# A graph network layer on one core: a node pair's statistics one step ahead, x in three buffers, POOL's additions after its gathers, and filler matmuls in the head

## The chip, the cores and the metric

One Trainium2 chip, one of its cores. The metric is the device time of one execution in microseconds (us), lower is better. The kernel before takes 1025.0 us (median of 3 runs, 1024.7 to 1025.88).

## The reference, cut to what matters

The nodes are normalised and rectified, `h = relu(layernorm(x))` with x 50000 x 128 in f32. The call is `gnn(objects=h, relations=edge_attr_128, senders=src, receivers=dst)`, with 25000 edges sorted by dst:

```python
rel_inputs  = concatenate([h[src], h[dst], edge_attr_128], -1)      # 25000 x 384
rel_effects = relu(rel_inputs @ re_w1 + re_b1) @ re_w2 + re_b2      # hidden 256, out 128
agg         = segment_sum(rel_effects, dst, 50000)
out         = x + (relu(concatenate([h, agg], -1) @ ea_w1 + ea_b1) @ ea_w2 + ea_b2)
```

Everything is f32; the kernel splits the operands of the first layers into a high and a low fp32r part and adds three products.

## The kernel before, in words

Edges are taken in 49 groups of 512 (e = 0 to 48), nodes in 49 pairs (j = 0 to 48) of tiles of 512, r = 1 and r = 2. `run` (L223) writes the same order out for every engine: edge steps for e = 0, 1, 2 (FIRST = 3), then `enter`, then 46 joint steps (e = 3 to 48 with pair j = e - 3), then 3 pair steps (j = 46 to 48). Each engine has its own `edge_step`, `joint_step` and `pair_step`; within it, instructions are issued in the order written. A second branch (`fast` false), for edges that don't lie near enough to their nodes, isn't taken with these inputs.

One joint step, by engine:

- SP (L326) loads the windows of edge results for pair j+1 (`win`, L280, 8 transfers), `ea_in` of e+2, x of pair j+2 (`load_x`, L258, two buffers), and stores `rel_row` (L266) and the results (L297).
- POOL (L429): `set_dst` (L375), the first 4 of 8 gathers of group e+2 (`gather`, L365), the addition `low_ea(e+1)` (L388, waits for ACT's `ea_hi`), the addition `keep_x(2, j)` (L381: xb = x + bias), the other 4 gathers, and `keep_x(1, j+1)`. `xb` has one buffer for each r, so an addition waits for the result that read the one before (L380).
- DVE (L908): statistics of edges e+1 and of pair j+1 (`bn_stats`, L712 and L717), totals, squares and spreads (L727 to L739), the result of tile 2 of pair j-1 (L789), `invert` (reciprocal L744, then `shift`, L746, both operands in SBUF), `normalise_edges(e+1)` (h, L755), the one-hot matrices `hot` of both tiles (`mark`, L795, both operands in SBUF), the low parts (`lo`, L768, L773, L762), the edge results (L781) and the results of tile 1 (L789).
- ACT (L659): `high_ea` (L598), `hidden` (L616: the bias and relu out of the two PSUM banks `l1_ps`), `deviations` (sqrt, L592), `normalise(1, j+1)` (h, L624) in pieces between the hidden calls, the high parts (L607, L609, L603), and `normalise(2, j+1)`.
- PE (L554): `layer1` of edges, tile 1 and tile 2, both halves c of the hidden layer (L505, L510), then `turn_nodes(1)` (L466), `sum_window(1)` (L474), `turn_edges` (L458), `layer2` of edges and of tile 1 (L520), `turn_nodes(2)`, `sum_window(2)`, `layer2` of tile 2.

`layer1(r, n, turn, c)` can't begin before ACT has emptied bank c of the tile before (L493), by

```python
wait(pe, hid_set, C * (turn - 1) + c + 1 if turn > 0 else 0)
```

and ACT's `normalise(1, j+1)`, which stands ahead of `hidden(1, ..., 0)` in ACT's order (L669), waits for the `shift` of this same step. In the head DVE works through `compare_rows`, `split_weights(0)`, `low_ea(0)`, `find_starts`, `decide`, a cast of dst and `split_weights(1)` before `prepare(0)` (L872 to L882). In `edge_step` (L884) the inverse of group e+1 comes after the results of group e.

## Time and profile before

| what | value |
|---|---|
| median of 3 runs | 1025.0 us (1024.7 to 1025.88) |
| the profiled execution | 1026.14 us |
| its span in the trace | 1024.3 us |
| PE busy | 937.8 us (92%) |
| DVE busy | 776.6 us (76%) |
| POOL busy | 593.0 us (58%) |
| ACT busy | 555.0 us (54%) |
| DMA, mean rate | 129 GB/s |

The span is what the trace covers; the profiled execution's own time is 1.8 us above it, and 1.1 us above the median. Times in the rows count from the span's start.

### The profile page before, as it was taken

How to read it: one execution, taken by the hardware profiler on the slowest of the kernel's cores; microseconds unless marked ns; L12 is line 12 of the kernel's file. 1: busy time of each engine (PE TensorE's matmuls, PEld its weight loads, DVE VectorE, ACT ScalarE, POOL GpSimd, SP SyncE). 2: the span in 40 equal slices, each digit the busy share in tenths (PEclk: the TensorE clock that was granted, in tenths of full speed). 3: DMA queues.
4: the chain of work that ended last, by engine and by line, in shares of the span. 5: the costliest groups of instructions: out<-in, count | busy, mean ns of one | idle time of the engine just before them, and what ended most of it. 6: DMA issues, size and time to landing. Idle time of an engine off the chain costs nothing.

```text
span 1024.3 us, 19955 instructions
## 1 busy us (share of the span) xinstructions
PE 937.8 (92%) x5994; PEld 824.5 (80%) x5994; DVE 776.6 (76%) x2062; ACT 555.0 (54%) x1083; POOL 593.0 (58%) x601
## 2 busy tenths in 40 slices
PE   1769999999999999999999999999999999999997
PEld 1558788788878878878887887888888788888886
DVE  5657778877877887787787788778778877877753
ACT  1235555565565556556555555655655565565554
POOL 7754656655664665666566566556646656665211
PEclk9979999999999999999999999999999999999999
DMA  5233544444453444445445444444544444454342
GB/s 167 75 83 94 154 127 128 126 153 127 125 162 120 132 132 143 128 130 159 125 125 152 128 129 128 152 125 129 161 117 131 134 143 127 130 160 125 87 126 74
DMA packets 114100, 132.51 MB, mean 129 GB/s; under 512 B 17984, under 2 KB 70080, under 8 KB 113984
## 3 DMA queue, kind: packets, MB, share of 16 engines
q1 hardware_dynamic: 101440, 105.43, 33.7%
q0 software_dynamic: 12544, 25.72, 10.1%
q8 instruction: 51, 0.84, 0.3%
q14 instruction: 65, 0.53, 0.2%
HBM read 92.07 MB, written 39.00 MB: 128 GB/s over the span
## 4 chain that ended last, share of the span: by engine, by line
PE 55%; DVE 35%; ACT 6%; issue 3%; DMA 1%; SPq 0%; ACTq 0%; DVEq 0%
PE l_ps L520 18%; PE l_ps L505 13%; DVE shift L746 11%; PE agg_ps L474 9%; DVE st L712 7%; DVE st L717 7%; PE l_ps L510 6%; PE edge_ps L458 4%; PE node_ps L466 4%; ACT hid L616 3%; DVE res L789 3%; DVE lo L773 3%; ACT hi L609 3%; DVE total L727 1%; DVE square L733 1%
## 5 line engine op out<-in xcount | busy, mean ns | idle before, releaser
L381 POOL TENSOR_TENSOR xb<-xin,b2n 128x512 f32<-128x512 f32 x98 | 126.4, 1291 | 295.7 <-DVE res L789 295.7
L365 POOL DMA_INDIRECT gath<-in_x,src_all x196 | 212.8, 1086 | 50.1 <-issue 32.3
L365 POOL DMA_INDIRECT gath<-in_x,dst_all x196 | 186.9, 954 | 61.3 <-issue 61.3
L624 ACT ACTIVATE h<-xin,shift,rs 128x128 f32<-128x128 f32 x392 | 170.2, 487 | 82.6 <-DVE shift L746 82.6
L505 PE MATMUL l_ps<-hi,w1n_hi 128*128 128x512 f32 x392 | 158.7, 405 | 44.5 <-ACT hid L616 44.5
L520 PE MATMUL l_ps<-w2n,hid 128*128 128x128 f32 x1568 | 191.0, 275 | 0.0
L520 PEld LDWEIGHTS l_ps<-w2n,hid 128*128 128x128 f32 x1568 | 183.0, 192 | 0.1
L768 DVE SCALAR_TENSOR_TENSOR lo<-node_ps,hi 128x512 fp32r<-128x512 f32 x98 | 67.7, 691 | 117.8 <-ACT hi L607 117.8
L616 ACT ACTIVATE hid<-l_ps,b1n 128x512 f32<-128x512 f32 x196 | 133.2, 680 | 39.1 <-PE l_ps L510 38.0
L505 PE MATMUL l_ps<-hi,w1n_lo 128*128 128x512 f32 x392 | 153.2, 391 | 0.0
L616 ACT ACTIVATE hid<-l_ps,b1e 128x512 f32<-128x512 f32 x98 | 67.6, 689 | 154.2 <-PE l_ps L510 154.2
L505 PEld LDWEIGHTS l_ps<-hi,w1n_hi 128*128 128x128 f32 x392 | 73.5, 187 | 81.5 <-ACT hid L616 64.0
L510 PE MATMUL l_ps<-lo,w1n_hi 128*128 128x512 f32 x392 | 121.7, 392 | 0.0
L755 DVE TENSOR_SCALAR h<-gath,rs,shift 128x128 f32<-128x128 f32 x392 | 113.9, 364 | 1.8
L746 DVE SCALAR_TENSOR_TENSOR shift<-total,rs 128x16 f32<-128x16 f32 (+1 forms) x52 | 111.7, 2147 | 1.8
L789 DVE TENSOR_TENSOR res<-l_ps,xb 128x512 f32<-128x512 f32 x98 | 67.7, 691 | 56.3 <-PE l_ps L520 56.2
L474 PE MATMUL agg_ps<-hot,win 128*128 128x128 f32 x784 | 105.6, 279 | 1.7 <-DVE hot L795 1.7
L474 PEld LDWEIGHTS agg_ps<-hot,win 128*128 128x128 f32 x784 | 96.9, 195 | 2.5 <-issue 2.5
L520 PE MATMUL l_ps<-w2e,hid 128*128 128x128 f32 x784 | 95.9, 276 | 2.3 <-ACT hid L616 2.3
L607 ACT ACTIVATE hi<-node_ps 128x512 fp32r<-128x512 f32 x98 | 58.1, 593 | 66.9 <-PE node_ps L466 66.9
L520 PEld LDWEIGHTS l_ps<-w2e,hid 128*128 128x128 f32 x784 | 91.4, 192 | 3.6 <-ACT hid L616 3.6
L510 PEld LDWEIGHTS l_ps<-lo,w1n_hi 128*128 128x128 f32 x392 | 73.6, 188 | 16.0
(92 smaller groups left out, 1481.8 us busy)
## 6 DMA issues: line engine op xcount, KB each, us to landing
win<-rel_rows SPq DMA_DIRECT2D x392, 66.0 KB
xin<-in_x_tiles SPq DMA_DIRECT2D x98, 256.0 KB, 4.4
out<-res SPq DMA_DIRECT2D x98, 256.0 KB, 2.3
rel_rows<-rel_row SPq DMA_DIRECT2D x49, 264.0 KB, 2.1
ea_in<-in_ea_t SPq DMA_DIRECT2D x49, 256.0 KB, 3.4
gath<-in_x,src_all POOLq DMA_INDIRECT x196, 3.6
gath<-in_x,dst_all POOLq DMA_INDIRECT x196, 3.2
w1e<-in_L_gnn_re_w SPq DMA_DIRECT2D x1, 384.0 KB
```

The costliest lines, as they stand in the source:

```text
L365: nc.gpsimd.indirect_dma_start(gath[b][:, s, k, :], None, x, bass.IndirectOffsetOnAxis(ap=idx[:, e * T + k:e * T + k + 1], axis=0)).then_i ...
L381: nc.gpsimd.tensor_tensor(xb[r][:, :, :], xin[r][j % 2][:, :, :], b2[1][:, :].unsqueeze(1).to_broadcast([P, T, D]), ALU.add).then_inc(xb_s ...
L474: last = nc.tensor.matmul(agg_ps[:, k * P:(k + 1) * P], win[r][:, k, 0:D], hot[r][:, k, :], start=True, stop=True)
L505: nc.tensor.matmul(l1_ps[c][:, :], part[:, q, c * P:(c + 1) * P], high, start=(i == 0 and part is w1hi[w]), stop=False)
L510: last = nc.tensor.matmul(l1_ps[c][:, :], w1hi[w][:, q, c * P:(c + 1) * P], low, start=False, stop=(i == len(srcs) - 1))
L520: last = nc.tensor.matmul(l2_ps[turn % 2][:, k * P:(k + 1) * P], hid[r][:, c, k * P:(k + 1) * P], w[:, c, :], start=(c == 0), stop=(c == C ...
L616: nc.scalar.activation(hid[r][:, c, :], l1_ps[c][:, :], ACT.Relu, bias=b[:, c:c + 1]).then_inc(hid_set, 1)
L624: last = nc.scalar.activation(h[r][:, k, :], xin[r][j % 2][:, k, :], ACT.Identity, bias=shift[:, b:b + 1], scale=rs[:, b:b + 1])
L712: last = nc.vector.bn_stats(st[:, t, :], gath[e % 2][:, t % 2, t // 2, :])
L746: nc.vector.scalar_tensor_tensor(out=shift[:, at], in0=total[:, at, 0], scalar=-0.5, in1=rs[:, at], op0=ALU.mult, op1=ALU.mult).then_inc(s ...
L755: last = nc.vector.tensor_scalar(h[0][:, s * T + k, :], gath[e % 2][:, s, k, :], rs[:, t:t + 1], shift[:, t:t + 1], ALU.mult, ALU.add)
L789: nc.vector.tensor_tensor(res[r][:, :, :], tiled(l2_ps[turn % 2]), xb[r][:, :, :], ALU.add).then_inc(results, 1)
```

## The change

A pair's statistics move a step ahead: in the joint step of edge group e and pair j DVE now takes the statistics of pair j+2, not j+1, and in the edge steps of e = 1 and 2 those of pairs 0 and 1. `rs` and `shift` get two buffers, x three buffers for each tile, `xb` two. ACT's `normalise` of both tiles of pair j+1 moves to the front of the step, ahead of and between the hidden calls, and `high_ea` from the front to behind `hidden(1, ..., 0)`. POOL issues all 8 gathers together, then `low_ea` and both `keep_x`. DVE makes the second one-hot matrix later. In the head, POOL writes its constants ahead of the first gathers, ACT runs one Sqrt at the start, DVE plans and prepares in another order and inverts group e+1 before the results of group e, and PE runs matmuls of the identity into `node_ps` (14 before the first transposes, 6 after each of the first three second layers).

The diff, without the assertion and the declarations of `root`, the extra buffers and their semaphores:

```diff
+        def pair_of(n):
+            j = n - FIRST + 1
+            return j if 0 <= j < NJ else None
+
         def stats_turn(j, fast):
-            if fast or j == 0:
-                return j + FIRST
-            return EG + j - 1
+            if fast or j < 2:
+                return j + FIRST - 1
+            return EG + j - 2
...
             def load_x(r, j):
-                wait(sp, normed[r], (j - 1) * T)
-                wait(sp, xb_set[r], j - 1)
+                wait(sp, normed[r], (j - 2) * T)
+                wait(sp, xb_set[r], j - 2)
...
-            for r in (1, 2):
-                load_x(r, 1)
+            for j in (1, 2):
+                for r in (1, 2):
+                    load_x(r, j)
...
-                    if j + 2 < NJ:
-                        load_x(r, j + 2)
+                    if j + 3 < NJ:
+                        load_x(r, j + 3)
...
             def keep_x(r, j, fast):
-                pool.wait_ge(x_loaded[r][j % 2], 16 * (j // 2 + 1))
-                if j > 0:
-                    pool.wait_ge(results, node_turn(r, j - 1, fast) + 1)
+                pool.wait_ge(x_loaded[r][j % 3], 16 * (j // 3 + 1))
+                if j > 1:
+                    pool.wait_ge(results, node_turn(r, j - 2, fast) + 1)
...
-            pool.wait_ge(idx_loaded, 32)
-            gather(0)
-            nc.gpsimd.iota(node_no[:, :], pattern=[[1, G]], base=0, channel_multiplier=0,
-                           allow_small_or_imprecise_dtypes=True).then_inc(consts, 1)
...
+            nc.gpsimd.iota(node_no[:, :], pattern=[[1, G]], base=0, channel_multiplier=0,
+                           allow_small_or_imprecise_dtypes=True).then_inc(consts, 1)
+            pool.wait_ge(idx_loaded, 32)
+            gather(0)
             gather(1)
             def edge_step(e, last, fast):
                 set_dst(e)
+                if e + 2 < EG:
+                    gather(e + 2)
                 if last:
                     pool.wait_ge(loaded[1], LOADS)
                     for r in (1, 2):
                         keep_x(r, 0, fast)
-                if FIRST <= e + 1 < EG:
+                if FIRST < e + 1 < EG:
                     low_ea(e + 1)
-                if e + 2 < EG:
-                    gather(e + 2)
             def joint_step(e, j):
                 set_dst(e)
                 if e + 2 < EG:
-                    gather(e + 2, range(0, 2))
+                    gather(e + 2)
                 if e + 1 < EG:
                     low_ea(e + 1)
-                if j > 0:
-                    keep_x(2, j, True)
-                if e + 2 < EG:
-                    gather(e + 2, range(2, T))
                 if j + 1 < NJ:
-                    keep_x(1, j + 1, True)
+                    for r in (1, 2):
+                        keep_x(r, j + 1, True)
...
+            def keep_busy(count):
+                for _ in range(count):
+                    nc.tensor.matmul(node_ps[:, 0:P], ident[:, :], ident[:, :], start=True, stop=True)
...
+            pe.wait_ge(ctrl_set, 1)
+            keep_busy(14)
             turn_edges(0)
...
                 layer2(0, turn)
+                if e < FIRST:
+                    keep_busy(6)
                 if e + 1 < EG:
                     turn_edges(e + 1)
...
+            act.wait_ge(consts, 7)
+            nc.scalar.activation(root[:, :], eps[:, :], ACT.Sqrt)
             high_ea(0, True)
...
             def joint_step(e, j):
+                if more:
+                    normalise(1, j + 1, True)
+                hidden(0, turn, 0, before_edge(e, True))
+                if more:
+                    normalise(2, j + 1, True, range(0, 2))
+                deviations(e + 1, some(e + 1, EG), pair_of(e + 1))
+                hidden(0, turn, 1, before_edge(e, True))
+                if more:
+                    normalise(2, j + 1, True, range(2, T))
+                hidden(1, turn + 1, 0, before_node(1, j, True))
                 if e + 1 < EG:
                     high_ea(e + 1, True)
-                hidden(0, turn, 0, before_edge(e, True))
-                if more:
-                    deviations(e + 1, slice(0 if e + 1 < EG else 2 * T, ST))
-                hidden(0, turn, 1, before_edge(e, True))
-                if more:
-                    normalise(1, j + 1, True, range(0, 1))
-                hidden(1, turn + 1, 0, before_node(1, j, True))
-                if more:
-                    normalise(1, j + 1, True, range(1, 3))
                 hidden(1, turn + 1, 1, before_node(1, j, True))
-                if more:
-                    normalise(1, j + 1, True, range(3, T))
                 hidden(2, turn + 2, 0, before_node(2, j, True))
                 hidden(2, turn + 2, 1, before_node(2, j, True))
                 if more:
...
-                    normalise(2, j + 1, True)
                     high_nodes(2, j + 1, True)
             def pair_step(j, fast):
                 if more:
-                    deviations(stats_turn(j + 1, fast), slice(2 * T, ST))
+                    normalise(1, j + 1, fast)
+                if j + 2 < NJ:
+                    deviations(stats_turn(j + 2, fast), None, j + 2)
                 hidden(1, turn, 0, before_node(1, j, fast))
                 hidden(1, turn, 1, before_node(1, j, fast))
                 if more:
-                    normalise(1, j + 1, fast)
+                    normalise(2, j + 1, fast)
...
             compare_rows()
+            find_starts()
             split_weights(0)
             low_ea(0)
-            find_starts()
             decide()
+            prepare(0, 0, None)
+            normalise_edges(0, range(T))
+            low_edges(0)
             dve.wait_ge(idx_loaded, 32)
             nc.vector.tensor_copy(dst_f[:, :], dst_all[:, :]).then_inc(dst_cast, 1)
             split_weights(1)
-            prepare(0, 0, None)
-            normalise_edges(0, range(T))
-            low_edges(0)
             def edge_step(e, last, fast):
                 if e + 1 < EG:
-                    what = (e + 1, e + 1, 0 if last else None)
-                    if e + 1 < FIRST:
+                    what = (e + 1, e + 1, pair_of(e + 1) if e + 1 <= FIRST else None)
+                    if e + 1 <= FIRST:
                         low_ea(e + 1)
-                    statistics(*what)
-                    totals(*what)
-                    squares(*what)
-                    spreads(*what)
+                    prepare(*what)
+                    normalise_edges(e + 1, range(0, 2))
                 edge_results(e, fast)
                 if e + 1 < EG:
-                    invert(*what)
-                    normalise_edges(e + 1, range(T))
+                    normalise_edges(e + 1, range(2, T))
                     low_edges(e + 1)
             def joint_step(e, j):
-                what = (e + 1, some(e + 1, EG), some(j + 1, NJ))
+                what = (e + 1, some(e + 1, EG), pair_of(e + 1))
...
-                for r in (1, 2):
-                    if more:
-                        mark(r, j + 1)
                 if more:
+                    mark(1, j + 1)
                     low_nodes(1, j + 1)
                 if e + 1 < EG:
                     low_edges(e + 1)
                 edge_results(e, True)
+                if more:
+                    mark(2, j + 1)
                 node_results(1, j, True)
...
             def pair_step(j, fast):
-                if more:
-                    prepare(stats_turn(j + 1, fast), None, j + 1)
+                if j + 2 < NJ:
+                    prepare(stats_turn(j + 2, fast), None, j + 2)
```

## Rows read from the trace of the kernel before

**Rows 1.** The page, part 1: busy time, share and instructions of each engine

```profile
PE 937.8 (92%) x5994; PEld 824.5 (80%) x5994; DVE 776.6 (76%) x2062; ACT 555.0 (54%) x1083; POOL 593.0 (58%) x601
```

**Rows 2.** Waits, 100 to 960 us: total us, times, longest

```profile
ACT h L624 <- DVE shift L746: 82.6, 44, 2.6
...
PE l_ps L505 <- ACT hid L616: 44.5, 43, 1.7
```

**Rows 3.** The page, part 4: the chain that ended last, by line

```profile
PE l_ps L520 18%; PE l_ps L505 13%; DVE shift L746 11%; PE agg_ps L474 9%; DVE st L712 7%; DVE st L717 7%; PE l_ps L510 6%; PE edge_ps L458 4%; PE node_ps L466 4%; ACT hid L616 3%; DVE res L789 3%; DVE lo L773 3%; ACT hi L609 3%; DVE total L727 1%; DVE square L733 1%
```

**Rows 4.** Timeline of one joint step: start, us, engine, line, operation, [idle before]

```profile
506.91 1.64 ACT L624 ACTIVATE h<-xin,shift,rs 128x128 f32<-128x128 f32 x4
...
510.35 1.28 POOL L381 TENSOR_TENSOR xb<-xin,b2n 128x512 f32<-128x512 f32 x1 [5.39 <-DVE res L789]
...
510.57 0.69 DVE L768 SCALAR_TENSOR_TENSOR lo<-node_ps,hi 128x512 fp32r<-128x512 f32 x1 [0.38 <-ACT hi L607]
...
512.35 0.48 PE L505 MATMUL l_ps<-ea_hi,w1e_hi 128*128 128x512 f32 x1
...
516.67 1.30 POOL L388 TENSOR_TENSOR ea_lo<-ea_in,ea_hi 128x512 fp32r<-128x512 f32 x1
516.74 0.69 ACT L616 ACTIVATE hid<-l_ps,b1e 128x512 f32<-128x512 f32 x1 [0.40 <-PE l_ps L510]
...
516.82 2.44 DVE L746 SCALAR_TENSOR_TENSOR shift<-total,rs 128x16 f32<-128x16 f32 x1
...
517.92 1.29 POOL L381 TENSOR_TENSOR xb<-xin,b2n 128x512 f32<-128x512 f32 x1
...
518.80 0.61 PE L510 MATMUL l_ps<-lo,w1n_hi 128*128 128x512 f32 x2
...
519.30 2.38 DVE L755 TENSOR_SCALAR h<-gath,rs,shift 128x128 f32<-128x128 f32 x8
...
519.70 0.67 ACT L616 ACTIVATE hid<-l_ps,b1n 128x512 f32<-128x512 f32 x1
...
520.42 0.50 PE L505 MATMUL l_ps<-hi,w1n_hi 128*128 128x512 f32 x1 [1.00 <-ACT hid L616]
...
521.37 1.28 DVE L795 SCALAR_TENSOR_TENSOR hot<-node_no,win 128x512 f32<-128x512 f32 x2
```

**Rows 5.** Timeline, PE: where joint steps e = 4, e = 48 and pair steps 46, 48 begin

```profile
96.59 0.48 PE L505 MATMUL l_ps<-ea_hi,w1e_hi 128*128 128x512 f32 x1
...
966.45 0.48 PE L505 MATMUL l_ps<-ea_hi,w1e_hi 128*128 128x512 f32 x1
...
984.00 0.48 PE L505 MATMUL l_ps<-hi,w1n_hi 128*128 128x512 f32 x1
...
1010.63 0.48 PE L505 MATMUL l_ps<-hi,w1n_hi 128*128 128x512 f32 x1
```

**Rows 6.** Timeline of a pair step: an addition of POOL and a mark of DVE

```profile
987.71 1.28 POOL L381 TENSOR_TENSOR xb<-xin,b2n 128x512 f32<-128x512 f32 x1 [4.43 <-DVE res L789]
...
988.44 1.10 DVE L795 SCALAR_TENSOR_TENSOR hot<-node_no,win 128x512 f32<-128x512 f32 x1 [0.88 <-DMA win<-rel_rows]
```

**Rows 7.** The page, parts 5 and 6: the gathers, busy and mean ns, us to landing

```profile
L365 POOL DMA_INDIRECT gath<-in_x,src_all x196 | 212.8, 1086 | 50.1 <-issue 32.3
L365 POOL DMA_INDIRECT gath<-in_x,dst_all x196 | 186.9, 954 | 61.3 <-issue 61.3
...
gath<-in_x,dst_all POOLq DMA_INDIRECT x196, 3.2
```

**Rows 8.** Timeline of the head: first h, last transposes of group 3, first joint step

```profile
24.69 2.14 DVE L755 TENSOR_SCALAR h<-gath,rs,shift 128x128 f32<-128x128 f32 x8
...
67.22 0.44 PE L458 MATMUL edge_ps<-ident,h 128*128 128x128 f32 x2 [0.20 <-DVE h L755]
...
77.03 0.77 PE L505 MATMUL l_ps<-ea_hi,w1e_hi 128*128 128x512 f32 x1
```

**Rows 9.** Busy time by stretch, 70 to 75 us, with the granted clock (PEclk)

```profile
70.00:75.00 5.00, 3.79 (x16) 3.24 (x16) 1.99 (x4) 3.51 (x8) 1.96 (x2) 0.50 0.24 54
```

More of the change, by code:

```diff
@@ L61, in gnn_program @@
         eps = sb("eps", [P, 1])
+        root = sb("root", [P, 1])
         node_no = sb("node_no", [P, G])
@@ L104, in gnn_program @@
         sd = sb("sd", [P, ST])
-        rs = sb("rs", [P, ST])
-        shift = sb("shift", [P, ST])
+        rs = [sb(f"rs{b}", [P, ST]) for b in range(2)]
+        shift = [sb(f"shift{b}", [P, ST]) for b in range(2)]
         hi = [sb(f"hi{r}", [P, parts[r], G], F32R) for r in range(3)]
@@ L111, in gnn_program @@
         hid = [sb(f"hid{r}", [P, C, G]) for r in range(3)]
-        xin = [None] + [[sb(f"xin{r}{b}", [P, T, D]) for b in range(2)] for r in (1, 2)]
-        xb = [None] + [sb(f"xb{r}", [P, T, D]) for r in (1, 2)]
+        xin = [None] + [[sb(f"xin{r}{b}", [P, T, D]) for b in range(3)] for r in (1, 2)]
+        xb = [None] + [[sb(f"xb{r}{b}", [P, T, D]) for b in range(2)] for r in (1, 2)]
         win = [None] + [sb(f"win{r}", [P, T, ROW]) for r in (1, 2)]
@@ L166, in gnn_program @@
         win_used = [None] + [sem(f"win_used{r}") for r in (1, 2)]
-        x_loaded = [None] + [[sem(f"x_loaded{r}{b}") for b in range(2)] for r in (1, 2)]
+        x_loaded = [None] + [[sem(f"x_loaded{r}{b}") for b in range(3)] for r in (1, 2)]
         xb_set = [None] + [sem(f"xb_set{r}") for r in (1, 2)]
@@ L218, in picked, with span @@
             return bank[0:NT, (q % 2) * (RUN + 1):(q % 2 + 1) * (RUN + 1)]
+        def span(e, j):
+            return slice(0 if e is not None else 2 * T, ST if j is not None else 2 * T)
         def some(k, count):
@@ L589, in _, with deviations @@
         def _(act):
-            def deviations(n, at):
+            def deviations(n, e, j):
+                at = span(e, j)
                 act.wait_ge(spread_set, n + 1)
@@ L623, in normalise @@
                     b = blocks(r).start + k
-                    last = nc.scalar.activation(h[r][:, k, :], xin[r][j % 2][:, k, :], ACT.Identity,
-                                                bias=shift[:, b:b + 1], scale=rs[:, b:b + 1])
+                    last = nc.scalar.activation(h[r][:, k, :], xin[r][j % 3][:, k, :], ACT.Identity,
+                                                bias=shift[j % 2][:, b:b + 1], scale=rs[j % 2][:, b:b + 1])
                 if T - 1 in ks:
@@ L647, in edge_step @@
                 if e + 1 < EG:
-                    deviations(e + 1, slice(0, ST if last else 2 * T))
+                    deviations(e + 1, e + 1, pair_of(e + 1) if e + 1 <= FIRST else None)
                     high_edges(e + 1)
@@ L697, in pair_step @@
                 if more:
[L698 to L700 removed]
+                    for r in (1, 2):
+                        high_nodes(r, j + 1, fast)
             run(act, edge_step, enter, joint_step, pair_step)
@@ L714, in statistics @@
                     for r in (1, 2):
-                        dve.wait_ge(x_loaded[r][j % 2], 16 * (j // 2 + 1))
+                        dve.wait_ge(x_loaded[r][j % 3], 16 * (j // 3 + 1))
                         for k in range(T):
-                            last = nc.vector.bn_stats(st[:, blocks(r).start + k, :], xin[r][j % 2][:, k, :])
+                            last = nc.vector.bn_stats(st[:, blocks(r).start + k, :], xin[r][j % 3][:, k, :])
                 last.then_inc(stats, 1)
-            def span(e, j):
-                return slice(0 if e is not None else 2 * T, ST if j is not None else 2 * T)
             def totals(n, e, j):
@@ L742, in invert @@
                 at = span(e, j)
+                b = (j if e is None else e) % 2
                 dve.wait_ge(deviation, n + 1)
-                nc.vector.reciprocal(rs[:, at], sd[:, at]).then_inc(inverse, 1)
+                nc.vector.reciprocal(rs[b][:, at], sd[:, at]).then_inc(inverse, 1)
                 dve.wait_ge(inverse, n + 1)
-                nc.vector.scalar_tensor_tensor(out=shift[:, at], in0=total[:, at, 0], scalar=-0.5, in1=rs[:, at],
+                nc.vector.scalar_tensor_tensor(out=shift[b][:, at], in0=total[:, at, 0], scalar=-0.5, in1=rs[b][:, at],
                                                op0=ALU.mult, op1=ALU.mult).then_inc(shift_set, 1)
@@ L754, in normalise_edges @@
                         t = 2 * k + s
-                        last = nc.vector.tensor_scalar(h[0][:, s * T + k, :], gath[e % 2][:, s, k, :], rs[:, t:t + 1],
-                                                       shift[:, t:t + 1], ALU.mult, ALU.add)
+                        last = nc.vector.tensor_scalar(h[0][:, s * T + k, :], gath[e % 2][:, s, k, :], rs[e % 2][:, t:t + 1],
+                                                       shift[e % 2][:, t:t + 1], ALU.mult, ALU.add)
                     last.then_inc(normed[0], 1)
```

27 lines of the change are left out of this document (11 added, 16 removed).

## The prediction

> **What bounds the kernel now.** I read the page's busy shares first: PE is busy 92% of the span, no other engine over 76% [rows 1]. So PE is the bound except where it waits, and the reader should look for what it waits for. The waits from 100 to 960 us give one answer: PE's first-layer matmuls waited 43 times for ACT's hidden activation, 44.5 us in all, and ACT's normalising waited 44 times, 82.6 us, for DVE's `shift` [rows 2]. The chain has `shift` on it with 11% of the span, an instruction over 128x16 numbers [rows 3].
>
> The timeline of one joint step shows why. POOL adds `ea_lo` from 516.67 and, with no gap, `xb` from 517.92 to 519.21. DVE's `shift` begins at 516.82 and ends at 519.26, when the second addition does: 2.44 us [rows 4]. Only then comes a piece of h on ACT, then hidden(1, c=0) at 519.70, then PE at 520.42. PE's last matmuls before it were the pair at 518.80; a pair takes 0.46 to the next start, so PE could have gone on at 519.26. The gap is 1.16 us.
>
> What the step is worth without it can be read off too. Steps e = 4 to 47 take (966.45 - 96.59) / 44 = 19.77 us each. Step e = 48 has no such gap; it takes 984.00 - 966.45 = 17.55 us [rows 5] and lacks only the 8 edge transposes, which I put at 0.11 us each, 0.89 in all (two take 0.44 with their tail at 67.22, [rows 8]). So a step without the gap is 18.44 us, 1.33 less than now: the gap plus some 0.17 by which matmuls run slower just after it.
>
> **The change, part by part.** Times within a step are counted from PE's first matmul of it (512.35 in the rows), t = 0.
>
> *Statistics a step ahead.* ACT's normalising of pair j+1 needs nothing of this step, so hidden(1, c=0) no longer stands behind `shift`. ACT now: four pieces of h, 1.64 us [rows 4], from t = -1.0; hidden(0, 0) at 2.35, when its bank is done; two pieces and the square root to about 4.0; hidden(0, 1) at t = 4.39 as now (516.74); two pieces of h, 0.8, to 5.73 (a hidden call lets the next instruction start 0.57 after it); hidden(1, 0) at 5.75, when PE's bank is done, to 6.45. PE wants it at 519.26 - 512.35 = 6.91, and its weight load a quarter of a microsecond before. Met, by 0.2 to 0.45. DVE's work is the same, 16 `bn_stats` and the small operations: no cost. x of pair j+3 is loaded at the same place of SP's queue, one step earlier than it is used, its waits long met; nothing on SP is queued behind a new wait. The third buffers cost no time beyond two more loads in the head.
>
> *POOL's order.* After the 8 gathers POOL waits for ACT's `ea_hi`, now behind hidden(1, 0): t = 6.32 to 6.94, so the additions begin at about t = 7.05, three in a row, 3 x 1.29 = 3.9 us, then `set_dst` and the gathers. A pair of gathers costs (1.09 + 0.26) + (0.95 + 0.31) = 2.61 us [rows 7], four pairs 10.4. They would end near t = 3.5 of the next step, so POOL is in time, and `shift`, at t = 4.47, meets no addition. The two `xb` buffers let both additions run without waiting for this step's results.
>
> What is late next? The marks also read two SBUF operands. In a pair step an addition ran from 987.71 to 988.99 and a mark that began at 988.44 took 1.10 us in place of 0.64 (two take 1.28), ending 0.55 after the addition [rows 6]: the mark waits too. So who comes first at t = 7 decides. DVE: `shift` from 4.47 in 0.2, h in 2.07 (519.30 to 521.37) [rows 4], mark(1) at t = 6.74. POOL is ready at 7.05. DVE wins by 0.3; POOL's additions then run from 7.4 to 11.3, beside `lo`, which reads PSUM and one SBUF operand and isn't slowed (0.69 us at 510.57 inside an addition). Mark(2) comes at t = 13.8, beside gathers only, and the sum needs it at 15.8. I take the contest as won: cost nought, bounded above by the rival below.
>
> [...]
>
> *Joint steps:* 44 x 1.33 = 58.5 us. At e = 3 PE has no such gap, so nothing there.
>
> *The head.* Joint steps begin at 77.03 now [rows 8]. DVE's order removes from the path to the first h: a cast and a weight split (about 1.2), the wait of `find_starts` behind the first split (about 1.5), and the table load at the first square root (1.3, now run while ACT is idle): first h 4.0 us earlier, at 20.7 (24.69). PE starts its 14 filler matmuls when the plan is decided, at about 17.5. Each is two passes of 128 columns, 0.44 us at half pace, 6.2 in all, or about 5 if the clock rises on the way, so the first transposes come at 22.6, not 21.2. From there the bound is POOL's gathers, which leave no gap: the cast of dst now stands behind DVE's low parts of group 0, so gathers of group 2 start at about 26.2, those of group 3 at 36.6, and their last one starts at 45.7 and lands 3.2 later [rows 7], at 48.9. DVE then needs the statistics of its last edges and of pair 1 (1.9), the small operations with root and `shift` (1.5), half of h (1.0), the edge results (0.6), the rest (1.0): transposes end near 55.2, against 67.66 [rows 8]. Computing the inverse before the results hides in that. POOL's two `xb` additions come after the gathers of group 4, at 56.6 to 59.2, across mark(1) of pair 0: about 1.0 late. [...] Joint steps begin at 65.6: 11.4 us. Bounds: 6, if the fillers and gathers all run late; 14, if PE keeps its clock through `enter`.
>
> *The tail.* Two pair steps take 1010.63 - 984.00 = 26.6 us [rows 5]; a joint step without its edge part (18.44 less 4.2, 0.9 and 1.8) would be 11.6 each. The square root still stands ahead of the first hidden call, and mark(2) behind the results of tile 1, so I take 1 of the 3 us.
>
> **Sum.** 58.5 + 11.4 + 1 = 70.9. The profiled execution took 1026.1, so 955.2; it stands 1.1 above the median, of which I let half count: 955.
>
> **Rivals.**
>
> *A, POOL wins the port.* If `ea_hi` ends 0.3 us earlier than I work out, or DVE's h are that much later, the additions start before mark(1), and it waits for all three, as `shift` waits for two now. It then ends at 7.05 + 3.9 + 0.64 = t = 11.6. PE wants it when its window sum begins, at t = 10.1, so the gap is 1.5, and with the slow matmuls after it, 1.7: a step of 20.15, 0.4 longer than now. 44 x 0.4 = 17, less 12.4 of head and tail: 1025 + 5 = 1030, slower. For it: a margin of 0.3 us, built from some ten durations, and a mark seen blocked. Against: both sides are tied to PE's same clock, and the durations hardly scatter. It decides at the moment when POOL's first addition begins ahead of the mark. If only each fourth step is lost, 11 x 1.7 = 19 us: 974.
>
> *B, ACT is late.* hidden(1, 0) has 0.2 to 0.45 us to spare behind pieces of h; if it slips by 0.3 past that, PE waits each step and loses 0.3 to 0.5 with the slow start: 13 to 22 us: 968 to 977. For it: ACT's order is tighter there than before; against: the bank is done only as ACT gets free.
>
> *C, the head gives little.* Fillers at half pace and gathers that land late eat most of it: 6 in place of 11.4: 961.
>
> *D, it doesn't do what it says.* The port isn't why `shift` is long, and it stays 2.4 us at its new place. PE is free of it anyway, since ACT no longer waits for it in the step, but the mark comes at t = 9.0 to 9.7, still ahead of 10.1: 955 to 960. It speaks against a large loss by this way.
>
> **The numbers.** Forecast (with C and D inside it): 0.70, range of its own 948 to 966. Steps partly lost, B or a part of A: 0.18. A in full: 0.08. Something that gives the same time: 0.02; slower in another way: 0.02. The predicted time is 955. The low end, 946, is a step of PE's own 18.44 with head and tail at their bests (14 and 3) and a little more. The high end, 980, takes in B and each fourth step lost. What is left out is A and its like, and a tail of B. A measurement tells apart about 0.2% (2 us). Faster 0.89, within 0.2% 0.02, slower 0.09.
>
> **What would show it.** Right: `shift` at 0.17 us in every joint step; no wait of PE's first layer for ACT in 100 to 900 us; steps of 18.4 to 18.5; POOL's wait now for ACT's `ea_hi`, not for DVE's results; marks at 0.68; joint steps beginning near 65 us. Wrong: marks of 3 to 4 us and a wait of the window sum for `hot` (A); PE waiting for hidden activations by tenths of a microsecond (B); gathers awaited in the head beyond 49 us (C); `shift` still long with no addition beside it (D).

## The result, and the profile after

The changed kernel takes 968.76 us (median of 4 runs, 968.49 to 972.73) against 1025.44 beside it: a ratio of 0.946 [0.943, 0.948]. Forecast were 955 and a range of 946 to 980. The profiled execution took 968.67, with a span of 966.9, 57.4 less than before.

The page of the changed kernel, parts 1, 4 and 5 (busy time; the chain; the gathers), against [rows 1, 3, 7]:

```profile
PE 938.2 (97%) x6058; PEld 834.2 (86%) x6058; DVE 674.7 (70%) x2057; ACT 553.1 (57%) x1082; POOL 577.2 (60%) x600
...
PE 93%; DVE 4%; issue 1%; ACT 1%; DMA 0%; POOL 0%; SPq 0%; DVEq 0%; POOLq 0%
...
L374 POOL DMA_INDIRECT gath<-in_x,dst_all x196 | 193.6, 988 | 59.9 <-issue 59.9
L374 POOL DMA_INDIRECT gath<-in_x,src_all x196 | 188.1, 960 | 52.2 <-issue 45.8
```

`shift` was 11% of the chain and is gone from it; what holds the end is now PE's own work. DVE's busy time fell by 102 us although it does the same work: it had been counted busy while it was held (`shift` alone 44 times, by some 2.3 us each). The waits of 100 to 900 us, against [rows 2], have no row of PE at all, and POOL now waits for ACT's `ea_hi`:

```profile
POOL ea_lo L397 <- ACT ea_hi L612: 209.5, 43, 14.7
DVE lo L780 <- ACT hi L621: 179.8, 85, 3.9
ACT hid L630 <- PE l_ps L519: 165.2, 215, 1.8
```

One joint step in the timeline, against [rows 4]; PE's first matmul, t = 0, is the second row:

```profile
308.06 1.64 ACT L638 ACTIVATE h<-xin,shift,rs 128x128 f32<-128x128 f32 x4
...
309.07 0.48 PE L514 MATMUL l_ps<-ea_hi,w1e_hi 128*128 128x512 f32 x1
...
313.55 0.17 DVE L758 SCALAR_TENSOR_TENSOR shift<-total,rs 128x16 f32<-128x16 f32 x1
...
313.76 2.15 DVE L767 TENSOR_SCALAR h<-gath,rs,shift 128x128 f32<-128x128 f32 x8
...
314.98 0.69 ACT L630 ACTIVATE hid<-l_ps,b1n 128x512 f32<-128x512 f32 x1
...
315.56 0.62 ACT L612 ACTIVATE ea_hi<-ea_in 128x512 fp32r<-128x512 f32 x1
...
315.82 0.68 DVE L807 SCALAR_TENSOR_TENSOR hot<-node_no,win 128x512 f32<-128x512 f32 x1
...
316.26 1.39 POOL L397 TENSOR_TENSOR ea_lo<-ea_in,ea_hi 128x512 fp32r<-128x512 f32 x1 [4.64 <-ACT ea_hi L612]
...
317.61 2.54 POOL L390 TENSOR_TENSOR xb<-xin,b2n 128x512 f32<-128x512 f32 x2
...
323.86 0.68 DVE L807 SCALAR_TENSOR_TENSOR hot<-node_no,win 128x512 f32<-128x512 f32 x1
```

`shift` takes 0.17 us with nothing of POOL's beside it, the mark begins at t = 6.75 and is 0.44 us ahead of POOL's first addition, and the addition is 0.1 us longer for it. Mark(2) begins at t = 14.8, 1.0 later than forecast, and still ends 0.6 us ahead of its sum. The starts of joint steps e = 3, 4, 48 and of the first pair step, in PE's timeline, against [rows 5, 8]:

```profile
64.73 0.48 PE L514 MATMUL l_ps<-ea_hi,w1e_hi 128*128 128x512 f32 x1
...
84.28 0.48 PE L514 MATMUL l_ps<-ea_hi,w1e_hi 128*128 128x512 f32 x1
...
908.53 0.48 PE L514 MATMUL l_ps<-ea_hi,w1e_hi 128*128 128x512 f32 x1
...
926.39 0.48 PE L514 MATMUL l_ps<-hi,w1n_hi 128*128 128x512 f32 x1
```

From these the span's 57.4 us come apart: the head 77.03 - 64.73 = 12.3; the 44 steps 44 x (19.77 - (908.53 - 84.28) / 44) = 44 x (19.77 - 18.733) = 45.6; step e = 3 nothing; step e = 48 17.86 in place of 17.55, -0.3; from the first pair step to the end 40.5 in place of 40.3, -0.2.

The head, in the timelines of PE, DVE and POOL, against [rows 8]:

```profile
17.29 5.28 PE L459 MATMUL node_ps<-ident 128*128 128x128 f32 x28 [1.97 <-DVE ctrl L870]
22.41 1.04 PE L467 MATMUL edge_ps<-ident,h 128*128 128x128 f32 x8
...
55.39 0.44 PE L467 MATMUL edge_ps<-ident,h 128*128 128x128 f32 x2 [0.30 <-DVE h L767]
...
56.56 2.50 POOL L390 TENSOR_TENSOR xb<-xin,b2n 128x512 f32<-128x512 f32 x2
...
57.70 1.91 DVE L807 SCALAR_TENSOR_TENSOR hot<-node_no,win 128x512 f32<-128x512 f32 x1
...
58.62 0.90 PE L475 MATMUL node_ps<-ident,h 128*128 128x128 f32 x4 [2.79 <-ACT h L638]
```

So the places came as forecast, and a step is 0.29 us longer than forecast without any engine waiting for another. That was the question for the runs.

### The profile page after: what moved, and what is told of

It reads as the page before. It is cut to its first block, busy times and chain, and to the rows that moved or that the text cites. A ratio compares the mean times of both kernels' runs of the same rounds, so it can differ in the third digit from the quotient of the medians.

```text
span 966.9 us, 20070 instructions
## 1 busy us (share of the span) xinstructions
PE 938.2 (97%) x6058; PEld 834.2 (86%) x6058; DVE 674.7 (70%) x2057; ACT 553.1 (57%) x1082; POOL 577.2 (60%) x600
## 4 chain that ended last, share of the span: by engine, by line
PE 93%; DVE 4%; issue 1%; ACT 1%; DMA 0%; POOL 0%; SPq 0%; DVEq 0%; POOLq 0%
PE l_ps L514 32%; PE l_ps L529 27%; PE l_ps L519 16%; PE agg_ps L483 9%; PE edge_ps L467 4%; PE node_ps L475 4%; PE node_ps L459 1%; DVE h L767 1%; DVE st L726 1%; DVE st L731 0%; DVE hot L807 0%; DVE lo L774 0%; DMA gath<-in_x,dst_all 0%; DMA drow_i<-in_dst_rows 0%; POOL gath L374 0%
## 5 line engine op out<-in xcount | busy, mean ns | idle before, releaser
L374 POOL DMA_INDIRECT gath<-in_x,dst_all x196 | 193.6, 988 | 59.9 <-issue 59.9
L374 POOL DMA_INDIRECT gath<-in_x,src_all x196 | 188.1, 960 | 52.2 <-issue 45.8
L397 POOL TENSOR_TENSOR ea_lo<-ea_in,ea_hi 128x512 fp32r<-128x512 f32 x45 | 63.1, 1401 | 217.0 <-ACT ea_hi L612 217.0
L630 ACT ACTIVATE hid<-l_ps,b1n 128x512 f32<-128x512 f32 x196 | 135.3, 690 | 81.9 <-PE l_ps L519 81.7
L638 ACT ACTIVATE h<-xin,shift,rs 128x128 f32<-128x128 f32 x392 | 165.0, 483 | 0.0
L514 PE MATMUL l_ps<-hi,w1n_hi 128*128 128x512 f32 x392 | 155.8, 398 | 0.6 <-ACT hid L630 0.6
L514 PE MATMUL l_ps<-hi,w1n_lo 128*128 128x512 f32 x392 | 155.4, 396 | 0.0
L767 DVE TENSOR_SCALAR h<-gath,rs,shift 128x128 f32<-128x128 f32 x392 | 105.7, 344 | 1.8
L514 PEld LDWEIGHTS l_ps<-hi,w1n_lo 128*128 128x128 f32 x392 | 73.9, 189 | 17.4
```

Source lines behind the costliest of these rows:

```text
L374: nc.gpsimd.indirect_dma_start(gath[b][:, s, k, :], None, x, bass.IndirectOffsetOnAxis(ap=idx[:, e * T + k:e * T + k + 1], axis=0)).then_i ...
L397: nc.gpsimd.tensor_tensor(ea_lo[e % 2][:, :], ea_in[e % 2][:, :], ea_hi[e % 2][:, :].bitcast(F32), ALU.subtract).then_inc(ea_lo_set, 1)
L514: nc.tensor.matmul(l1_ps[c][:, :], part[:, q, c * P:(c + 1) * P], high, start=(i == 0 and part is w1hi[w]), stop=False)
L630: nc.scalar.activation(hid[r][:, c, :], l1_ps[c][:, :], ACT.Relu, bias=b[:, c:c + 1]).then_inc(hid_set, 1)
L638: last = nc.scalar.activation(h[r][:, k, :], xin[r][j % 3][:, k, :], ACT.Identity, bias=shift[j % 2][:, b:b + 1], scale=rs[j % 2][:, b:b + 1])
L767: last = nc.vector.tensor_scalar(h[0][:, s * T + k, :], gath[e % 2][:, s, k, :], rs[e % 2][:, t:t + 1], shift[e % 2][:, t:t + 1], ALU.mult ...
```

## The experiments

Each time is a median beside runs of the kernel before on the same chip (1024.8 to 1025.7 throughout). An address below is where a tensor begins in a partition, in bytes, read from the program that each run's kernel.py builds; the traces hold no addresses. The change declares `root` and second buffers for `rs` and `shift` ahead of the high and low parts, and `hi0`, at 79232 before, begins at 79392: 160 further, of which `root` makes 32 and the two buffers 64 each.

**Where the operands lie, first look.** A matmul of 512 columns starts every 0.227 us before and every 0.234 us after. The weights and the work are the same; the places of the moving operands (`hi`, `lo`, `ea_hi`, `ea_lo`, 128x512 in each matmul's row, beside weights of 128x128) aren't. Theory L says that these set the pace.

```diff
 e1, on the kernel after:           e2, on the kernel before:
-  root = sb("root", [P, 1])       +  root = sb("root", [P, 1])   # unused
   ...
+  root = sb("root", [P, 1])
```

In e1 `root` is the last tensor, and `hi0` begins at 79360. In e2 an unused one is put ahead, and `hi0` begins at 79264. 79232 and 79360 are multiples of 64, 79392 is 32 past one.

> The kernel after, with the one-element tensor of the first Sqrt placed behind all others in SBUF, so that the first layer's operands (hi, lo, ea_hi, ea_lo) start at multiples of 64 bytes again, as in the kernel before, and not 32 bytes past one. No instruction changes. In the kernel after, a joint step has no wait of PE and takes 18.73 us, not the 18.44 that I worked out, because its 42 matmuls of 512 columns follow each other every 0.234 us, not every 0.2275. Theory L (the operands' place in SBUF sets the pace): the pace goes back to 0.2275, a joint step takes 18.44, and the whole 46 x 0.29 = 13 us less, 955 to 957. Rival G (the pace is that of a PE that never idles, or of the traffic beside it): 0.234, 18.73 and 968.8, no change.

> The kernel before, with an unused one-element tensor put behind eps, which moves all later tensors of SBUF by 32 bytes and changes nothing else. Theory L: every 512-column matmul goes to 0.234; joint step e = 48, which has no wait, goes from 17.55 to 17.85; of the others only the part of PE's work that lies on the chain (12 such matmuls) shows, so 19.77 becomes about 19.85, and the whole 1028 to 1031. Rival G: nothing moves, 1025.

e1: 965.11 us, 0.942 [0.940, 0.945], steps of 18.65. e2: 1026.72, 1.0016 [1.0006, 1.0025]: steps of 19.78, hardly longer, since PE waits there in any case, but the matmuls that follow no wait now start every 0.233 us, and step e = 48, which has no wait of PE, takes 17.83 in place of 17.55 (17.85 expected). The 1028 to 1031 expected for the whole weren't reached: the steps lost 0.01 us and not 0.08, and joint steps began 0.9 us earlier (76.11, 77.03). The pace moves with the place in both directions. In e1 it moved by a quarter of what was looked for, because 79360 isn't the place of before either.

**The same places as before.** On the kernel after, `rs1`, `shift1` and `root` are declared last, so that every operand of the first layers lies where it lay before.

```diff
-  rs = [sb(f"rs{b}", [P, ST]) for b in range(2)]
-  shift = [sb(f"shift{b}", [P, ST]) for b in range(2)]
+  rs = [sb("rs0", [P, ST])]
+  shift = [sb("shift0", [P, ST])]
   ...
+  rs.append(sb("rs1", [P, ST]))
+  shift.append(sb("shift1", [P, ST]))
+  root = sb("root", [P, 1])
```

> The kernel after, with the Sqrt's element and the second buffers of rs and shift placed behind the other tensors, so that every operand of the first layer stands at the very address of the kernel before. e1, which only restored multiples of 64 bytes, brought the pace from 0.234 to 0.232 and the step from 18.73 to 18.65. Theory L2 (the rest is the place too: an address modulo 128 or 256 bytes): 0.227, a step of 18.44, 955 to 957 us. Rival G (the rest is that of a PE that never waits in a step): 0.232, 18.65, 965.

956.1 us (954.75 to 956.57, 5 runs), 0.932 [0.931, 0.933], steps of 18.44: the forecast's step and its time. Then two kernels on this one move tensors by 128 bytes, with unused tensors between:

```diff
+  gap_a = sb("gap_a", [P, 32])    # e9 alone, ahead of hi, lo, ea_hi, ea_lo
   ...
+  gap_b = sb("gap_b", [P, 32])    # e9 and e10, behind ea_lo
```

> The kernel of e6 with hi, lo, ea_hi and ea_lo, the moving operands of the first layer, 128 bytes further in SBUF (an unused tensor of 128 bytes ahead of them), and all tensors behind them 256 bytes further (one more of 128 behind them). Theory M (it is the moving operands' start modulo 256 bytes that sets the pace: 128 in the kernel before and e6, 0 in e1, 32 in the kernel after): 0.2265 goes to 0.231, the step from 18.44 to 18.65, 965 us. Rival R (it is another tensor behind them, hid, xin, hot or win, modulo 256 bytes): the step stays 18.44, 956.

> The kernel of e6 with only the tensors behind ea_lo moved by 128 bytes. Theory M: nothing moves, a step of 18.44, 956 us. Rival R: the pace and the step are e1's, 0.231 and 18.65, 965.

e9 (the four operands by 128, the rest by 256): 967.07 us, 0.943 [0.941, 0.945], steps of 18.65. e10 (only the rest, by 128): 955.92, 0.934 [0.932, 0.936], steps of 18.44. So it is the place of these four (Theory M), not of what lies behind them. (Of e9's 4 runs two took 965 and two 969; more on that under the head.) The groups of PE's 512-column matmuls between 100 and 900 us, first e6, then e9, then after (count, busy us and mean ns of one):

```profile
L516 PE MATMUL l_ps<-hi,w1n_hi 128*128 128x512 f32 x344 | 133.8, 389 | 0.0
```

```profile
L518 PE MATMUL l_ps<-hi,w1n_hi 128*128 128x512 f32 x344 | 135.0, 393 | 0.0
```

```profile
L514 PE MATMUL l_ps<-hi,w1n_hi 128*128 128x512 f32 x344 | 136.4, 396 | 0.0
```

Same matmuls, same granted clock (1.00 in 100 to 900 us in all three), no wait: 389, 393, 396 ns. Put together, by where `hi0` begins (starts are the mean time from one matmul to the next over the steps between 100 and 900 us, in steps or parts of steps without a wait):

| `hi0` begins at (modulo 256) | kernels | starts, us | joint step, us |
|---|---|---|---|
| 79232 (128) | before, e3, e6, e10 | 0.227 | 18.44 (before 19.77 with its wait) |
| 79360 (0) | e1, e9 | 0.232 | 18.65 |
| 79264 (160) | e2 | 0.233 | 19.78, with the wait |
| 79392 (32) | after, e8 | 0.234 | 18.73 |

The 42 such matmuls of a step make 42 x 0.0071 = 0.30 us (0.2343 less 0.2272), against 18.73 - 18.44 = 0.29 for the step. Two things the table doesn't show. No kernel moved the operands by a whole 256 bytes, so that the period is 256, and not 512 or more, is a guess. And only the move by 128 bytes was tried on the four alone (e9, e10); the moves by 32 (e2, and e1 against after) took along all that is declared behind `eps`.

**POOL's order alone.** Does the gain of the steps hang on the statistics a step ahead? In e3 the kernel before gets POOL's order of the joint steps and nothing else.

```diff
-                    gather(e + 2, range(0, 2))
+                    gather(e + 2)
                 low_ea(e + 1); keep_x(2, j, True)
-                if e + 2 < EG:
-                    gather(e + 2, range(2, T))
```

> The kernel before, with one part of the change alone: POOL issues the 8 gathers of a joint step together and then its three additions. Statistics, buffers, ACT, DVE, PE, the head and all places in SBUF stay as before. Theory P (the gap was the shared path of POOL's additions and DVE's shift, and moving the additions alone removes it): shift takes 0.17 us, PE's gap of 1.16 us goes, a joint step takes 18.4 to 18.7, and the whole 1025 - 44 x 1.1 to 1.3 = 967 to 977. Rival S (only the statistics a step ahead can take shift off PE's path, since ACT's pieces of h still stand ahead of hidden(1, 0)): most of the gap stays, 19.3 or more, over 1000. The pace of its 512-column matmuls also speaks on the open 0.2 us of a step: 0.227 if the tensors' places set it, 0.232 if a step without a gap does.

966.49 us, 0.943 [0.941, 0.944], steps of 18.444. In 100 to 900 us PE waits for nobody and ACT waits once, 0.7 us, for `shift`, whose median is 174 ns. The additions have moved onto the second mark, and in 26 of the joint steps it waits for both; in 17 it is done before the first begins. (The third addition, `xb` of tile 1, comes later by itself, since it waits for the result that read the one buffer.) The timeline of e3, in a step of the first kind:

```profile
417.81 3.58 DVE L793 SCALAR_TENSOR_TENSOR hot<-node_no,win 128x512 f32<-128x512 f32 x1 [1.58 <-DMA win<-rel_rows]
...
418.32 1.28 POOL L388 TENSOR_TENSOR ea_lo<-ea_in,ea_hi 128x512 fp32r<-128x512 f32 x1
...
419.55 1.28 POOL L381 TENSOR_TENSOR xb<-xin,b2n 128x512 f32<-128x512 f32 x1
...
421.31 0.68 DVE L766 SCALAR_TENSOR_TENSOR lo<-node_ps,hi 128x512 fp32r<-128x512 f32 x1
```

3.58 us in place of 0.68, and no PE time is lost: DVE has room there. The mark's row begins 0.5 us ahead of the first addition, and it is still the mark that waits. The whole gain of the joint steps, 44 x (19.77 - 18.444) = 58.3 us, is three lines of POOL's order.

**The rival A on purpose.** How much would it have cost if POOL had come first? Three kernels start the additions earlier. All put `high_ea` at the front of ACT's step and stand on e1 (compare with its 18.65); POOL waits for one more thing, each for a different one:

```diff
             def joint_step(e, j):
                 gather(e + 2)
+                pool.wait_ge(hid_set, C * edge_turn(e, True) + 3)   # e4: hidden(1, 0)
+                pool.wait_ge(normed[0], T * (e + 1) + 3)            # e7: third quarter of h
+                pool.wait_ge(hid_set, C * edge_turn(e, True) + 2)   # e5: hidden(0, 1)
                 low_ea(e + 1)
```

> The kernel of e1 (after, operands at 64-byte multiples) with rival A of the prediction brought about: ACT makes ea_hi at the front of the step, and POOL waits, before its three additions, for hidden(1, 0) to end (t = 6.45) in place of ea_hi, so that the additions begin at about t = 6.55, ahead of mark(1) at t = 6.75. If the price of rival A is right, mark(1) waits for all three and takes some 4.2 us in place of 0.68, ending at t = 11.0, the window sum of tile 1 waits for it by 0.9 to 1.0 us, and a joint step takes 1.0 to 1.2 us more than in e1: 1000 to 1008 us. Rival: DVE gets in between two additions, or ahead of them, and the step is that of e1, 955 to 958.

> The kernel of e4, but POOL's additions wait for the third quarter of DVE's h in place of hidden(1, 0), and so begin at about t = 6.3 to 6.4, with two h and mark(1) still to come (e4's first addition had its row 0.13 us ahead of the mark and still came second). If rival A's price is right, the mark waits for three additions, to about t = 10.1 to 10.3, and is done at 10.8 to 11.0; the window sum of tile 1 (t = 10.3) waits 0.6 to 0.9 us, the step becomes 19.3 to 19.6 and the whole 992 to 1006. Rival: DVE again comes first and the step is e4's, 18.65 and 966.

> As e4, but POOL waits for hidden(0, 1) to end (t = 5.08), so that its three additions begin at t = 5.15, in the middle of the eight h of DVE (t = 4.7 to 6.8), and end at 9.0. [...] Rival N (h is not held up, only the mark is): h end at 6.8 as now, mark(1) waits until 9.0 and ends at 9.65, ahead of the 10.1 at which PE wants it: the step of e1, 955 to 958.

e4 took 966.76 us (steps of 18.65), e7 965.97 (18.65), e5 985.64, 0.961 [0.959, 0.962] (19.08). Their timelines, e4, e7, e5:

```profile
413.19 1.96 POOL L397 TENSOR_TENSOR ea_lo<-ea_in,ea_hi 128x512 fp32r<-128x512 f32 x1 [4.06 <-ACT hid L631]
...
413.32 0.68 DVE L808 SCALAR_TENSOR_TENSOR hot<-node_no,win 128x512 f32<-128x512 f32 x1
```

```profile
405.93 3.12 DVE L768 TENSOR_SCALAR h<-gath,rs,shift 128x128 f32<-128x128 f32 x8
...
407.64 1.33 POOL L397 TENSOR_TENSOR ea_lo<-ea_in,ea_hi 128x512 fp32r<-128x512 f32 x1 [3.84 <-DVE h L768]
...
408.93 2.98 POOL L390 TENSOR_TENSOR xb<-xin,b2n 128x512 f32<-128x512 f32 x2
...
408.97 1.80 DVE L808 SCALAR_TENSOR_TENSOR hot<-node_no,win 128x512 f32<-128x512 f32 x1
```

```profile
415.45 5.17 DVE L768 TENSOR_SCALAR h<-gath,rs,shift 128x128 f32<-128x128 f32 x8
...
415.99 1.29 POOL L397 TENSOR_TENSOR ea_lo<-ea_in,ea_hi 128x512 fp32r<-128x512 f32 x1 [5.18 <-ACT hid L631]
...
417.24 2.53 POOL L390 TENSOR_TENSOR xb<-xin,b2n 128x512 f32<-128x512 f32 x2
...
420.54 0.68 DVE L808 SCALAR_TENSOR_TENSOR hot<-node_no,win 128x512 f32<-128x512 f32 x1
```

In e4 the addition's row begins 0.13 us ahead of the mark, and it is the addition that is long (1.96 for 1.3): the mark takes 0.68 to 0.69 in every step from 100 to 900 us, so e4 doesn't test A's price. In e7, which does (marks of 1.79 to 1.80 in the same stretch), the step of 19.3 to 19.6 us expected didn't come. The eight h take 3.12 us, 2.14 in e4, and end at 409.05, 0.08 after the first addition; the mark takes 1.80 beside the two `xb` additions, 1.1 more than in e4: held for one addition and not three. DVE is done at 410.77, 0.6 us before PE loads the sum's first weights (411.40). In e5 the eight h, 2.15 us elsewhere, take 5.17 while three additions run beside them; the marks come late, and the window sum waits 42 times for `hot`, 0.2 us at the most. The step grows by 0.42, of which those waits are 0.18; the rest isn't assigned. That additions hold up h, for which the author put e5 at 1004 to 1010 us, is right in kind, and far too large in size: eight h took 5.17 us (e5) and 3.12 (e7) beside additions and 2.15 without.

**The head.** e8 is the kernel after without its 32 filler matmuls.

```diff
             pe.wait_ge(ctrl_set, 1)
-            keep_busy(14)
...
-                if e < FIRST:
-                    keep_busy(6)
```

> The kernel after without any filler matmul in the head (14 and 3 x 6 left out; nothing of the computation is). Theory Q (the head is bound by POOL's gathers, and the fillers only keep PE's clock): the first transposes come at 21.2, not 22.4, but the first group's 18 first-layer matmuls run at half pace for some 4 us, so DVE's cast of dst, which starts the gathers of group 2, comes within 0.5 us of now; joint steps begin at 64.7 plus 0 to 1.5, and the whole is 968 to 971. Rival F (the fillers give the head its speed): PE runs at half pace in groups 1 and 2 too, each some 2 to 4 us longer, joint steps begin at 68 to 72, 972 to 976.

969.77 us, 0.947 [0.945, 0.949], joint steps from 65.88 where after has 64.73: 1.0 to 1.2 us, inside Theory Q's 0 to 1.5 and well below Rival F's 3 and more. The size is rough, since e6 and e10 have the same instructions in the head, and their joint steps begin at 66.16 and 64.95. The windows of 10 to 25 and 55 to 66 us (PE, PEld, DVE, ACT, POOL busy; granted clock; DMA share; GB/s), of after and then of e8:

```profile
10.00:25.00 15.00, 8.68 (x48) 7.44 (x49) 12.64 (x48) 1.82 (x4) 10.67 (x11) 1.00 0.65 203
...
55.00:66.00 11.00, 6.40 (x33) 5.22 (x33) 6.39 (x9) 6.81 (x16) 9.11 (x10) 0.84 0.36 94
```

```profile
10.00:25.00 15.00, 5.17 (x19) 3.16 (x20) 12.78 (x47) 1.90 (x4) 10.67 (x11) 0.62 0.59 202
...
55.00:66.00 11.00, 6.66 (x29) 5.48 (x29) 6.37 (x9) 5.82 (x13) 9.29 (x10) 0.63 0.36 101
```

The clock is 1.00 against 0.62 while the first transposes are awaited, and 0.84 against 0.63 around `enter`. Most of the head's 12.3 us aren't the fillers'.

**Is the rest of the change needed?** e12 is e3 with the head's edits (POOL's constants and gathers first, the early square root, DVE's order, the fillers) and `root` last: two x buffers, and statistics in the step before, as in the kernel before.

> The kernel before with POOL's order in the joint steps and with the head's part of the change (POOL's gathers ahead of the copy, the square root's table early, the order of VectorE's work, the fillers), the operands at the addresses of before; x stays in two buffers and the statistics of a pair stay in the step before it. Theory E (the change's statistics a step ahead and its third buffers bring nothing here, the head's gain comes from the rest): joint steps begin at 62 to 66 us, steps of 18.44, 953 to 957 us. Rival (the head's gain hangs on the statistics standing ready a step earlier): joint steps begin at 68 us or later, or the first of them are longer than 19, and the time is 958 to 966. By the run with POOL's order alone (966.5, joint steps from 77) less a head of 11 to 12 us Theory E gives 955.

958.52 us (958.31 to 959.44, 5 runs), 0.935 [0.934, 0.936]: steps of 18.444, joint steps from 67.16. Neither side had it: the joint steps are Theory E's, the start and the time lie between the two or with the rival, and the reason is neither's. (The bound of 19 for the first step was badly put: it takes 19.93, but 19.46 in e6, too.) e12 kept `ea_lo` of e = 3 on POOL (the change gives it to DVE), and so has three additions in a row where the first mark comes. The timelines of POOL, DVE and PE:

```profile
56.95 2.50 POOL L382 TENSOR_TENSOR xb<-xin,b2n 128x512 f32<-128x512 f32 x2
...
59.40 1.26 POOL L389 TENSOR_TENSOR ea_lo<-ea_in,ea_hi 128x512 fp32r<-128x512 f32 x1
```

```profile
57.37 3.85 DVE L803 SCALAR_TENSOR_TENSOR hot<-node_no,win 128x512 f32<-128x512 f32 x1
```

```profile
61.28 2.08 PE L477 MATMUL agg_ps<-hot,win 128*128 128x128 f32 x8 [2.36 <-DVE hot L803]
```

This is rival A's picture, once: a mark of 3.85 us behind additions, and 2.36 us of PE. Against e6 (956.1) e12 is 2.4 us longer, and that holds the statistics ahead, the third buffers and this `ea_lo` together.

The end of the head is decided by what of DVE's the two `xb` additions meet. In the profiled runs of e9 and e4 they hold four h (4.04 us for 1.1 in e9), and joint steps begin at 68.99 and 68.68; in after, e1, e7, e8 and e10 they hold the first mark (1.9 us for 0.68), and joint steps begin at 64.5 to 65.9. Those two runs, 969.5 and 970.1, were the longest of their kernels; the others of e4 took 965.4 to 967.0. A gap of about 4 us between runs of one kernel stands in seven of the ten kernels with this head or nearly this head (after: three at 968.5 to 968.9, one at 972.7) and in none of before, e3 and e12. So what the additions meet seems to change from run to run; only one run of each kernel has a trace, so this is argued, not shown. Differences of a few us between heads say little about an edit.

**A try at a better version.** e11, on e6: the two `xb` additions of pair 0 go from the head into the first joint step, ACT normalises pair 0 earlier, DVE makes both marks first in `enter`, and in the pair steps mark(2) comes ahead of the results.

```diff
+                if j == 0:                     # POOL, joint_step
+                    for r in (1, 2): keep_x(r, 0, True)
...
+                mark(1, 0); mark(2, 0)         # DVE, enter, ahead of low_nodes
...
+                mark(2, j + 1)                 # DVE, pair_step, ahead of node_results
```

> The kernel of e6, to beat it. Head: ACT normalises pair 0 ahead of the hidden calls of e = 2, POOL's xb additions of pair 0 go to the joint step of j = 0, and DVE makes both one-hot matrices of pair 0 before the low parts. Tail: in the pair steps DVE makes the second one-hot matrix before the results of tile 1. If, as in the traces, the head's last stretch is PE waiting 2.8 us for ACT's h, then for a mark that an addition held up, joint steps begin 2 to 3.5 us earlier; and each of the two pair steps loses its wait of 1.0 us: 951 to 953 us. Rival: DVE and the gathers bound the head anyway and windows come late in the tail: 955 to 956.

954.16 us (953.43 to 955.96, 5 runs), 0.931 [0.929, 0.932]: the lowest median of all, 14.6 us below the change and 1.9 below e6, whose runs it overlaps (954.75 to 956.57). The 951 to 953 expected weren't reached, and the rival's 955 to 956 isn't quite it either. Joint steps begin 1.3 us sooner than in e6 (64.88, 66.16), but e10, with e6's head, has 64.95, so that this isn't shown to be the edit's; step e = 3 gives 0.4 of it back (19.87, 19.46). The second edit brought nothing: the marks in the tail now wait for their windows (6.3 us in 4 waits), and from step e = 48 to the end it takes 954.1 - 896.11 = 58.0 us, where e6 takes 57.6.

## Why the prediction was right, and by how much not

The whole range, 946 to 980, holds 968.8; the 948 to 966 that the forecast gave itself doesn't. The time lies where B was put, 968 to 977, and B didn't happen: what was missing stood in no rival.

*The port.* The prediction speaks of a port that POOL and DVE contend for. What the traces show is that one instruction is long while the other engine's runs: before, `shift` 2.44 us beside two additions and 0.17 without; in e3, a mark 3.58 us and 0.68; in e6, an addition 1.56 us beside a mark and 1.3 without. No run shows a port.

*The steps* (58.5 forecast, 45.6 measured). The mechanism held at every place: `shift` 0.17 us, hidden(1, 0) at t = 5.91, `ea_hi` to 7.11, mark at 6.75, additions at 7.2 and until 11.1, no wait of PE. What was mis-sized is the term 44 x 1.33, from "a step without the gap is 18.44": it took the work of PE as unchanged. It is, but its pace isn't: the new declarations move the first layer's operands, and 512-column matmuls start every 0.234 us in place of 0.227. e6 gives 18.44 when the operands are put back, so the 1.33 was right for the change's order and 0.29 a step, 12.9 us in all, were lost to three declarations. No part of the prediction asked what a new tensor moves.

*Which edit brings it.* The prediction gave the statistics a step ahead and POOL's order as one. e3 shows that POOL's order alone does it; the first is only insurance for ACT, and nothing in 44 steps draws on it.

*The head* (11.4, 12.3 measured). Fillers ended, and the first transposes came, at 22.41 (22.6); group 3's last gather began at 45.4 (45.7); its transposes ended at 55.83 (55.2); the additions ran from 56.56 to 59.06 (56.6 to 59.2) and made mark(1) 1.2 us late (1.0). From the transposes' end to the joint steps it took 8.9. The forecast's 65.6 has 9.4 there, the time of the kernel before (67.66 to 77.03, granted clock 0.57 in 67.6 to 77 us); no run shows them for the kernel after, whose 8.9 us had a granted clock of 0.81 (55.8 to 64.7 us). The other heads, 64.5 to 69.0 us with the same edits, say that some of this agreement is luck: in e9's, where the additions hold h, the joint steps begin 4.3 us later.

*The tail* (1 forecast, -0.5 measured, step e = 48 with it) was too high. From that step's start to the end it is 1024.3 - 966.45 = 57.85 us before, 966.9 - 908.53 = 58.4 after, and 954.6 - 896.99 = 57.6 in e6, at the pace of before: half of the miss of 1.5 is the pace, half an order that brings 0.25 in place of 1.

*Sum.* 955 + 12.9 for the pace + 1.5 for the tail - 0.9 for the head = 968.5, where 968.8 was measured.

*The rivals.* A's margin was 0.44 us in the kernel after, but 0.27 to 0.31 in e6, at the pace that the forecast worked with: the 0.3 was right. The sign that A was to be known by, POOL's first addition ahead of the mark, doesn't decide: in e4 its row came first and no mark was held, in e3 the mark's row came first and it was held. A's price, three additions and 1030 us, was too high where it could be tried: with a mark held in each step (e7) nothing was lost, and with POOL well ahead, inside h, 0.42 us a step. Three additions in a row did hold a mark in e12's head. B had 0.2 to 0.45 us forecast for hidden(1, 0); it began at t = 5.91 and PE waited only in step e = 3, once, 0.6 us. C and D didn't come.

## What to carry to other kernels

Before moving work between engines, look for a short instruction that is long: 128x16 numbers in 2.44 us, ending 0.05 us after POOL's second addition, named the neighbour, and three lines of order were worth 58 us. Where a change adds a tensor, put it behind the operands of the matmuls, or compare the starts of equal matmuls before and after: here 3% of PE's pace (0.234 us for 0.227) went without a wait in any row. Where an instruction of one engine is held beside another's, it was enough to place the other's where the held engine has room; e3's mark is held for 2.9 us and costs nothing.

## What the runs showed of the hardware

PE's matmuls of 512 fp32r columns run at a pace that depends on where the moving operands lie in the partition: 0.227 us from start to start with `hi0` at 79232 (e6, e10), 0.232 with the four 128 bytes further (e9), both at a granted clock of 1.00. With more tensors moved along it was 0.234 at 79392 (after). The first layers' weights begin at 128 modulo 256 in all kernels; whether it is the moving operand's own place that counts or its place against the weights', and which of the four operands, wasn't tried, and the cause inside the chip is open.

Which of the two waits, POOL's addition or DVE's mark, isn't told by the rows' order. The mark's row begins ahead of the first addition's by 0.27 to 0.31 us in e6 and by 0.44 us in the kernel after, and in every step POOL waits (additions of 1.56 and 1.39 us for 1.3). In e3 it begins ahead by 0.12 to 0.65 us in 26 steps, and in each of them the mark waits, for both additions. In e4 the addition's row begins 0.13 us ahead, and the addition waits (1.96 us). In e3 POOL comes to the addition without a wait, in the three others ACT has just released it; whether that decides wasn't tried.

A mark beside a run of additions waited for one in e7 (1.80 us), for two in e3 (3.58), for three in e12 (3.85). The prediction took it that who comes first decides: that fits e12 for the addition under way, but not by itself a wait that spans the next additions, nor e7, where DVE came in between two, and not e3 and e4, if the rows' starts are the order of issue. What decides between them wasn't settled.
